# Gate layer of a graph network: one source tile in sixteen gathered by TensorE, with one-hots kept in memory from the layer before

### Which function is being tuned?

```python
h = jnp.maximum(_layernorm(x), 0.0)                       # message layer
msg = jax.nn.relu(h[src] + edge_attr_96)
aggr = jax.ops.segment_sum(msg, dst, num_segments=3125)
h2 = jax.nn.relu((h + aggr) @ W1 + b1) @ W2 + b2
x = x + (h + jax.nn.relu(h2))

h = jnp.maximum(_layernorm(x), 0.0)                       # gate layer
edge_input = jnp.concatenate([h[src], edge_attr_32], axis=-1)
messages = _gelu(edge_input @ mW1 + mb1) @ mW2 + mb2
gates = jax.nn.sigmoid(_gelu(edge_input @ gW1 + gb1) @ gW2 + gb2)
aggregated = jax.ops.segment_sum(messages * gates, dst, num_segments=3125)
combined = jnp.concatenate([h, aggregated], axis=-1)
update = _gelu(combined @ uW1 + ub1) @ uW2 + ub2
x = x + _layernorm(h + update) * ln_g + ln_b
```

### What does the change do?

The message layer stores in memory, once per two groups, the one-hot of the pair's last tile (`keep_pick`, 125 partitions of 6400 bytes). The gate layer loads it back (`load_pick`, two buffers), splits `first` into three bf16 parts that stay in SBUF (`parts`), and in odd groups TensorE adds the gathered rows of the last tile onto that tile's edge product in PSUM, with 75 matmuls of 192 columns behind the edge product. GpSimd gathers 7 tiles in odd groups; VectorE adds seven tiles and copies the eighth. TensorE waits for the whole split ahead of its first edge products. `hid` and the scratch `rest` share memory with `onehot` and `gated`.

```diff
--- before.py
+++ after.py
@@ -824,6 +824,7 @@
         hidden = m.sem("hidden"); hidden_out = m.sem("hidden_out")
         mixed = m.sem("mixed"); mixed_out = m.sem("mixed_out")
         root_asked = m.sem("root_asked"); root_done = m.sem("root_done")
+        kept = m.sem("kept")
         block = ctx.enter_context(nc.Block())
 
         @block.sync
@@ -833,6 +834,11 @@
                     sp.wait_ge(widened, c - 1)
                 sp.dma_start(src_row[:, c % 2, :], src_rows[c, :].unsqueeze(0).to_broadcast([NP, WIDE * EP])
                              ).then_inc(row_loaded[c % 2], 16)
+
+            def keep_pick(c):
+                sp.wait_ge(picked, WIDE * (c + 1))
+                sp.dma_start(g["picks"][c, :, :], pick[:, WIDE - 1, :, :].rearrange("p t e -> p (t e)")
+                             ).then_inc(kept, 16)
             load_row(0)
             load_row(1)
             sp.dma_start(dst_i[:, :], dst).then_inc(loaded, 16)
@@ -846,9 +852,13 @@
                     sp.wait_ge(added, group - RING + 1)
                 sp.dma_start(edge[:, r, :, :].rearrange("p k d -> p (k d)"),
                              edges[group, :, :]).then_inc(edge_ready[r], 16)
-                c = group // 2 + 2
-                if group % 2 == 0 and c < NG // 2:
-                    load_row(c)
+                if group % 2 == 0 and group >= 4:
+                    load_row(group // 2)
+                if group % 2 == 0 and group >= RING - 1:
+                    keep_pick((group - RING + 1) // 2)
+            for c in range((NG - RING + 1) // 2, NG // 2):
+                keep_pick(c)
+            sp.wait_ge(kept, 16 * (NG // 2))
 
         @block.gpsimd
         def _(pool):
@@ -914,6 +924,8 @@
                 for i, k in picked_tiles(group):
                     if i >= WIDE:
                         dve.wait_ge(gathered, i - WIDE + 1)
+                        if i % WIDE == WIDE - 1:
+                            dve.wait_ge(kept, 16 * c)
                     at = i % WIDE * EP
                     source = wide[c % 2][:, at:at + EP].unsqueeze(1).to_broadcast([NP, NT, EP])
                     nc.vector.tensor_tensor(pick[:, i % WIDE, :, :], source, spread(node_no[:, :], EP),
@@ -1091,8 +1103,11 @@
         shift_sb = m.sb("shift", [NP, D], F32)
         mw2T = m.sb("mw2T", [D, D + 1], F32)
         joint = m.sb("joint", [D + 1, D], F32)
-        hid = m.sb("hid", [D, 2, 4 * NP], F32)
+        hid = onehot[0:D, :, :, :].rearrange("p a k w -> p (a k w)")[:, 0:8 * NP].rearrange("p (a w) -> p a w", a=2)
         t = m.sb("t", [NP, NT, D], F32)
+        pick = m.sb("pick", [NP, 2, NT, EP], BF16)
+        parts = m.sb("parts", [NP, NT, 3, 2 * D], BF16)
+        rest = gated[0:NP, :, :, :].rearrange("p a k d -> p a (k d)").rearrange("p a (n d) -> p a n d", d=2 * D)
         sums = m.ps("sums", [128, 8, BANK], F32)
         total = [sums[0:D + 1, b, 0:SPAN] for b in (6, 7)]
         stored = m.sem("stored"); loaded = m.sem("loaded"); made = m.sem("made"); chain = m.sem("chain")
@@ -1101,7 +1116,9 @@
         first_stored = [m.sem(f"first_stored{i}") for i in range(2)]
         rows_ready = [m.sem(f"rows_ready{r}") for r in range(RING)]
         edge_ready = [m.sem(f"edge_ready{r}") for r in range(SLOTS)]
-        cleared = m.sem("cleared")
+        cleared = m.sem("cleared"); most_added = m.sem("most_added")
+        rounded = m.sem("rounded"); rested = m.sem("rested"); rounded_rest = m.sem("rounded_rest")
+        split = m.sem("split"); picked = [m.sem(f"picked{i}") for i in range(2)]
         edge_mixed = m.sem("edge_mixed"); added = m.sem("added"); rows_used = m.sem("rows_used")
         gate_in = m.sem("gate_in"); weighed = m.sem("weighed"); gate_sum = m.sem("gate_sum")
         gate_out = m.sem("gate_out"); group_done = m.sem("group_done")
@@ -1136,8 +1153,15 @@
             def load_edges(group):
                 to = edge[:, group % SLOTS, :, :].rearrange("p h e -> p (h e)")
                 sp.dma_start(to, edges_T[group, :, :]).then_inc(edge_ready[group % SLOTS], 16)
+
+            def load_pick(c):
+                if c >= 2:
+                    sp.wait_ge(edge_mixed, 2 * c - 2)
+                sp.dma_start(pick[:, c % 2, :, :].rearrange("p t e -> p (t e)"),
+                             g["picks"][c, :, :]).then_inc(picked[c % 2], 16)
             for group in range(SLOTS):
                 load_edges(group)
+            load_pick(0)
             tiles = table.rearrange("(t p) d -> p t d", p=NP)
             for q, (m0, n) in enumerate(GROUPS):
                 sp.wait_ge(first_out, q + 1)
@@ -1145,6 +1169,8 @@
             for group in range(SLOTS, NG):
                 sp.wait_ge(edge_mixed, group - SLOTS + 1)
                 load_edges(group)
+                if group % 2:
+                    load_pick(group // 2)
             for i, (m0, m1) in enumerate(CHUNKS):
                 sp.wait_ge(written, i + 1)
                 sp.dma_start(out.rearrange("(t p) d -> p t d", p=NP)[:, m0:m1, :], x[:, m0:m1, :]).then_inc(stored, 16)
@@ -1164,7 +1190,7 @@
                 r = group % RING
                 if group >= RING:
                     pool.wait_ge(rows_used, group - RING + 1)
-                for k in range(GT):
+                for k in range(GT - group % 2):
                     at = group * GT + k
                     nc.gpsimd.indirect_dma_start(
                         out=rows[:, r, k, :], out_offset=None, in_=table,
@@ -1178,6 +1204,17 @@
 
         @block.scalar
         def _(act):
+            def round_first(q):
+                m0, n = GROUPS[q]
+                act.wait_ge(first_out, q + 1)
+                nc.scalar.activation(parts[:, m0:m0 + n, 0, :], first[:, q % 2, 0:n, :],
+                                     ACT.Copy).then_inc(rounded, 1)
+
+            def round_rest(q):
+                m0, n = GROUPS[q]
+                act.wait_ge(rested, q + 1)
+                nc.scalar.activation(parts[:, m0:m0 + n, 1, :], rest[:, q % 2, 0:n, :],
+                                     ACT.Copy).then_inc(rounded_rest, 1)
             act.wait_ge(joined, 1)
             nc.scalar.activation(mw2T[:, :], sums[0:D, 6, 0:D + 1], ACT.Copy).then_inc(joined_out, 1)
             act.wait_ge(joined, 2)
@@ -1187,6 +1224,13 @@
                 nc.scalar.activation(hT[:, m0 * NP:(m0 + n) * NP].rearrange("p (n w) -> p n w", w=NP),
                                      sums[0:D, q % 2, 0:n * 128].rearrange("p (n w) -> p n w", w=128)[:, :, 0:NP],
                                      ACT.Copy).then_inc(hT_out, 1)
+                if q:
+                    round_first(q - 1)
+                if q > 1:
+                    round_rest(q - 2)
+            round_first(len(GROUPS) - 1)
+            round_rest(len(GROUPS) - 2)
+            round_rest(len(GROUPS) - 1)
 
             def activate(group):
                 r = rows[:, group % RING, :, :]
@@ -1225,23 +1269,58 @@
             dve.wait_ge(made, 3)
             link(nc.vector.tensor_scalar(gb2_sb[:, :], gb2_sb[:, :], 0.5, None, ALU.mult))
             link(nc.vector.tensor_copy(dst_f[:, :], dst_i[:, :]))
-            for q, (m0, n) in enumerate(GROUPS):
+
+            def bias_first(q):
+                m0, n = GROUPS[q]
                 dve.wait_ge(first_ready, q + 1)
                 if q >= 2:
                     dve.wait_ge(first_stored[q % 2], 16 * (q // 2))
+                    dve.wait_ge(rested, q - 1)
                 got = sums[0:NP, 2 + 2 * (q % 2):4 + 2 * (q % 2), :].rearrange("p b (a d) -> p (b a) d", d=256)
                 nc.vector.tensor_tensor(first[:, q % 2, 0:n, :], got[:, 0:n, 0:2 * D],
                                         b1_sb[:, :].unsqueeze(1).to_broadcast([NP, n, 2 * D]),
                                         ALU.add).then_inc(first_out, 1)
 
+            def take_rest(q):
+                m0, n = GROUPS[q]
+                dve.wait_ge(rounded, q + 1)
+                if q >= 2:
+                    dve.wait_ge(split, q - 1)
+                nc.vector.tensor_tensor(rest[:, q % 2, 0:n, :], first[:, q % 2, 0:n, :], parts[:, m0:m0 + n, 0, :],
+                                        ALU.subtract).then_inc(rested, 1)
+
+            def take_last(q):
+                m0, n = GROUPS[q]
+                dve.wait_ge(rounded_rest, q + 1)
+                nc.vector.tensor_tensor(parts[:, m0:m0 + n, 2, :], rest[:, q % 2, 0:n, :], parts[:, m0:m0 + n, 1, :],
+                                        ALU.subtract).then_inc(split, 1)
+
+            for q in range(len(GROUPS)):
+                bias_first(q)
+                if q:
+                    take_rest(q - 1)
+                if q > 1:
+                    take_last(q - 2)
+            take_rest(len(GROUPS) - 1)
+            take_last(len(GROUPS) - 2)
+            take_last(len(GROUPS) - 1)
+
             def add_edges(group):
                 turn, r = divmod(group, RING)
-                dve.wait_ge(rows_ready[r], 16 * GT * (turn + 1))
```

(32 more changed lines are left out.)

### Where does the old version spend its time?

One profiled execution on the slowest core, in us unless ns is written; L12 is line 12 of the kernel. 1 busy time (PEld: TensorE's weight loads), 2 busy tenths in 40 slices (PEclk: granted clock), 3 DMA queues, 4 the chain that ended last, 5 costly groups with the idle time before them and its releaser, 6 DMA issues. The chain is left out here.

```text
span 3614.8 us, 58663 instructions
## 1 busy us (share of the span) xinstructions
PE 2715.7 (75%) x19895; PEld 1963.7 (54%) x19896; DVE 2260.7 (63%) x3741; ACT 561.3 (16%) x968; POOL 1426.2 (39%) x1449
## 2 busy tenths in 40 slices
PE   3777777999999899978787777785466775667764
PEld 0121112999999877766565555563244553444433
DVE  6998888633333643369898888883355555555555
ACT  0011222400000231111111111111111111111111
POOL 0000000000000000027777777770677777777772
PEclk9998998799999989989999999985777668776686
DMA  0000000000000000023333333421333333333331
GB/s 27 0 0 0 0 0 0 3 2 1 2 2 2 1 4 1 2 57 94 103 93 96 101 93 93 103 73 33 90 91 89 91 91 92 91 91 91 91 88 27
DMA packets 109412, 181.36 MB, mean 50 GB/s; under 512 B 38965, under 2 KB 73303, under 8 KB 109193
## 3 DMA queue, kind: packets, MB, share of 16 engines
q0 software_dynamic: 58016, 108.47, 11.8%
q1 hardware_dynamic: 51177, 69.80, 7.0%
HBM read 173.36 MB, written 4.80 MB: 49 GB/s over the span
## 5 line engine op out<-in xcount | busy, mean ns | idle before, releaser
L1169 POOL DMA_INDIRECT gate_rows<-first_rows,all_src_i x784 | 756.9, 965 | 278.1 <-issue 238.5
L867 POOL DMA_INDIRECT msg_rows<-h_rows,all_src_i x637 | 644.4, 1012 | 194.0 <-issue 192.8
L855 POOL IOTA msg_node_no<- 125x25 f32 x1 | 0.2, 161 | 1595.7 <-POOLq L631 1595.7
L1021 PE MATMUL msg_sums<-msg_parts,msg_pick 125*128 125x288 bf16 x3675 | 500.9, 297 | 163.8 <-DVE msg_pick L919 163.3
L561 PE MATMUL hop_sums<-dense_work,dense_counts 125*128 125x192 f16 x6250 | 522.3, 247 | 14.7 <-DVE dense_work L521 4.8
L561 PEld LDWEIGHTS hop_sums<-dense_work,dense_counts 125*128 125x128 f16 x6250 | 519.5, 98 | 17.3 <-DVE dense_work L521 6.2
L1375 PE MATMUL gate_sums<-gate_onehot,gate_passed 128*97 128x64 f32 x1584 | 252.3, 342 | 357.5 <-DVE gate_onehot L1280 357.5
L1021 PEld LDWEIGHTS msg_sums<-msg_parts,msg_pick 125*128 125x128 bf16 x3675 | 360.8, 101 | 287.3 <-DVE msg_pick L919 187.5
L919 DVE TENSOR_TENSOR msg_pick<-msg_sums,msg_node_no 125x3200 bf16<-125x3200 f32 x147 | 508.0, 3484 | 1.4 <-ACT msg_sums L878 1.0
L1375 PEld LDWEIGHTS gate_sums<-gate_onehot,gate_passed 128*97 128x97 f32 x1584 | 234.4, 252 | 442.9 <-DVE gate_onehot L1280 442.9
L1244 DVE TENSOR_TENSOR gate_rows<-gate_rows,gate_sums 128x1536 f32<-128x1536 f32 x98 | 171.9, 1754 | 451.7 <-DMA gate_rows<-first_rows,all_src_i 451.7
(11 more groups left out here) (241 smaller groups left out, 2544.1 us busy)
## 6 DMA issues: line engine op xcount, KB each, us to landing
msg_edge<-edges SPq DMA_DIRECT2D x98, 384.0 KB, 6.4
gate_edge<-edges SPq DMA_DIRECT2D x98, 128.0 KB, 2.1
gate_rows<-first_rows,all_src_i POOLq DMA_INDIRECT x784, 2.6
msg_rows<-h_rows,all_src_i POOLq DMA_INDIRECT x637
msg_src_row<-src_rows SPq DMA_DIRECT2D x49, 187.5 KB
first_rows<-gate_first SPq DMA_DIRECT2D x6, 375.0 KB
all_x<-x SPq DMA_DIRECT2D x1, 1171.9 KB
h_rows<-all_h SPq DMA_DIRECT2D x6, 187.5 KB
```

What stands on the lines that cost most here:

```text
L867: nc.gpsimd.indirect_dma_start(out=rows[:, r, k, :], out_offset=None, in_=table, in_offset=bass.IndirectOffsetOnAxis(ap=src_i[:, at:at + 1 ...
L1021: last = nc.tensor.matmul(got_rows[i % WIDE], pick[:, i % WIDE, j, :], parts[:, j, :], start=(j == 0), stop=(j == NT - 1))
L1169: nc.gpsimd.indirect_dma_start(out=rows[:, r, k, :], out_offset=None, in_=table, in_offset=bass.IndirectOffsetOnAxis(ap=src_i[:, at:at + 1 ...
```

### What were the times without the change?

| | |
|---|---|
| time, median of 3 | 3615.99 us (3608.41 to 3617.21) |
| profiled execution | 3616.59 us, span 3614.8 us, mean granted TensorE clock 0.866 |
| busy over the span | PE 75%, PEld 54%, DVE 63%, ACT 16%, POOL 39% |
| POOL's gathers of the gate layer, L1169 | 784, 756.9 us busy, mean 965 ns |
| POOL's gathers of the message layer, L867 | 637, 644.4 us busy, mean 1012 ns |
| chain that ended last | POOL gate_rows L1169 21%, issue 7%, nothing else over 1% |
| DVE L1244 (add_edges) waiting for gathers, 2800 to 3100 us | 127.8 us in 29 waits |
| DVE pick L919 (message layer) | 147, 508.0 us busy, mean 3484 ns |

### What did the forecast say?

GpSimd's serial gathers were taken to bound the gate layer, before and after the change. The terms summed as 3616 - 62 + 5 + 4 = 3563 us, with a range of 3544 to 3594 us.

### Faster or slower?

About level: a run takes 0.29% more time than it did.

The changed kernel takes 3622.75 us (median of 11, 3618.7 to 3626.67) against 3612.26 us for the kernel before in the same comparison: ratio 1.0029, interval 1.0020 to 1.0038. It is slower by 10 us. The forecast was 3563 us, 53 us less than the 3616 it started from and 49 less than the 3612.26 measured here.

The account below looks back on a forecast made before the run.

Parts of the forecast that it names:

- the term for the stores in the message layer: Message layer: storing 0.8 MB of one-hots per pair of groups just fits in 17 us; 5 us allowed for stalls.
- the gain: Gate layer: one gather fewer in each odd group takes 49 x 1.27 = 62 us off GpSimd's path.
- the 75 matmuls: Gate layer, TensorE: 75 added matmuls of 192 columns at 84 ns each, 6.3 us per pair of groups.
- The risk given as the strongest: Gate layer: clock stays at 0.72, TensorE needs 22.8 us per pair, total 3739 us; slower overall was given 0.08.
- The clock rose: Gate layer: TensorE's granted clock was expected to rise from 0.72, so a pair needs some 14.7 us.
- the 16 matmuls of the sums: Gate layer, TensorE: with the risen clock, 16 such matmuls take about 1.6 us instead of 2.87.
- an edge product: Gate layer, TensorE: with the risen clock, the edge products take about 2.6 us.
- The 20.5 us: Gate layer: TensorE's matmul time per pair of groups without a clock rise, 14.2 us plus the added 6.3 us.
- the 19.1 us that GpSimd was to need: Gate layer: GpSimd's time for the 15 gathers of a pair of groups after the change.
- The 4 us for the gate layer's start: Start of the gate layer: 4 us added, an estimate, for loading the first one-hots ahead of the table's stores.

### Why was the prediction wrong?

**The main cause.** The forecast was 3563 us, 53 us faster than the 3616 it started from, and the kernel became 10 us slower (3622.75 against 3612.26), because the message layer grew by 53 us, between its first and last one-hot of targets from 821.9 to 875.0 us. It now stores 0.8 MB of one-hots out of SBUF, into memory, for every two groups. While such a store runs, the sequencers of VectorE and TensorE need up to 3.1 and 3.3 us for a read of the step table from SBUF that takes 0.75 us otherwise. VectorE's read stands between its adding of the edges and its adding of the sums, and once in two groups it comes right after the store is issued: there VectorE stood still for about 1.95 us instead of 0.33, and over the layer it idled 120.6 us ahead of the sums in place of 35.1. VectorE, whose work already filled 88% of that layer, became its bound. With all but one store taken away the kernel took 3569.45 us and the layer 819.2; with all stores kept and VectorE's reads moved behind its long one-hot instructions 3575.58 us and 829.6, though the reads stayed slow (up to 3.5 us). So 45 of the 53 us come back once VectorE's read lies off its path, with every store kept.

**The step that failed** is the term for the stores in the message layer, "so the store just fits. I allow 5 us for stalls there". The prediction asked only whether a store ends before its buffer is written again, 17 us later, and that was right: no wait for it shows. It did not ask what else uses SBUF beside the store, and the sequencers' reads of the step table stand nowhere in it. The term was 5 us and is 53. It is the store that matters and not its size alone: with 48 of the 49 stores turned into loads of as many bytes, the reads stayed at 0.75 us and the layer took 837.2 us, 38 less.

**The second term that was off** is the gain. Taking 49 gathers out was to save 62 us at 1.27 us each. The time from the first gather to the last fell by 44.5 us, since the rest came 1.294 us apart and not 1.270. With the loads of one-hots left out it fell by 6.3 us more, and without the 75 matmuls, in a single execution, by another 1.6. Of the other 10 us the traces account for nearly all. A gather that begins during a VectorE instruction with both inputs in SBUF ends 0.82 us after it, in all 401 gathers of 0.98 us or more of four traces of this layer. Most groups have one such, behind the adding of the edge products; in odd groups that adding is now split and followed by a copy, the instruction comes 0.19 us later, and the gather lasts that much longer: an estimate of 49 x 0.19, 9 us. One more, 49 x 0.02, is because the 1.27 us hold a group's share of this one longer gather, which does not go with a gather of 1.25 us. The loads work through the same meeting, as far as the traces tell: the gathers that meet VectorE's scaling of the one-hots of targets take 9.9 us in all above 0.945 each with the loads and 2.2 without. No run moved VectorE's instructions to test it.

**What was right.** The risk given as the strongest, that TensorE's clock stays at 0.72 and TensorE becomes the bound at 3739 us, did not come. The clock rose to 0.91 with the denser work; the 75 matmuls took 6.35 us (6.3 forecast), the 16 matmuls of the sums mostly 1.5 to 1.6 us and at times 2.87 (1.6 forecast), and an edge product 2.80 us and at times up to 4.62 (2.6 forecast). The 20.5 us that the prediction gave TensorE for a pair of groups without that rise mix two granted clocks, 14.2 us read at 0.72 and 6.3 us at 0.99; at 0.72 throughout it is the 22.8 us of the risk. Neither fits into the 19.1 us that GpSimd was to need, so nothing hung on it. GpSimd stayed the bound. The 4 us for the gate layer's start were not needed: last one-hot of the message layer to first gather took 95.6 us before and 94.8 after.

Forecast against measured, by the profiled spans: gate layer -62, measured -44.5; message layer +5, measured +53.1; start +4, measured -0.8; the rest -3.1, within what two runs differ. Together these make the 4.7 us between the two profiled executions; between the medians it is 10.5.

### What carries over to other kernels?

A transfer "off the critical path" has two questions to answer: does it land in time, and what small things beside it use the same memory. Look for reads of tables into registers in loops with run-time bounds. In the waits they showed only as "issue", and their own rows show the duration. Put them where a long instruction is already under way, so that a slow read costs nothing. With that one move, six lines of code, the change that lost 10 us gains 33 (3575.58 against the 3608.51 us measured beside it, ratio 0.9907).

An engine off the critical path can also lengthen the instructions of the one on it. Where single instructions of the bounding engine are longer than the others, look in the timeline at what another engine was doing when each began, and at how much later that work ended.

### What did the runs show of the hardware?

A register read from SBUF by a sequencer lasts 742 to 782 ns undisturbed and up to 3.6 us beside a DMA store of 0.8 MB out of SBUF. Beside loads of the same size the median stays at 0.75 us on VectorE and 0.77 on TensorE. The Trainium skill, "DMA: Bandwidth & Descriptors", section "Latency and other measured facts", gives about 600 ns as the floor of a `tensor_load`. The traces here lie above that floor in every read.

VectorE's long instructions do not feel the store: the 3200-element one-hots take 3484 ns in the mean in both kernels. The Trainium skill, "SBUF — State Buffer", section "SBUF: two separate sides", says that the engine ports and the DMA ports of SBUF cannot contend with each other. These traces agree for VectorE's one-hots. A sequencer's read did lengthen beside a store; whether it goes through such a port, no run here shows.

GpSimd's gathers here take 0.95 us, and longer when they begin during a VectorE instruction with two inputs in SBUF: they then end 0.82 us after it (401 of 401 gathers of 0.98 us or more in the gate layers of four traces, up to 1.71 us). Those that began at the same moment, within 0.05 us, could stay at 0.95.

TensorE's granted clock followed its work both ways: 0.72 in the gate layer of the kernel before, 0.91 with the 75 matmuls, 0.75 with these taken out again. The kernel's time did not follow the clock, since GpSimd set the pace of the layer in all three.
